# One attention and mixture-of-experts layer on one core: a wide row maximum, aggregated norms applied by ScalarE, ranks one element later

## The chip, the core and the metric

The kernel runs on 1 core of one Trainium2 chip. The metric is the device time of one execution in microseconds; of several runs the median counts, and less is better.

## What is computed

The input x has 8 elements of 512 rows by 256 columns, the context 8 elements of 1024 keys by 192 columns. The layer is, cut to what matters:

```python
def _layernorm(x, axis=-1, eps=1e-05):
    m = jnp.mean(x, axis=axis, keepdims=True)
    v = jnp.var(x, axis=axis, keepdims=True)
    return (x - m) / jnp.sqrt(v + eps)

# attention: 8 heads of 64, softmax over 1024 keys
sim = jnp.einsum('bihd,bjhd->bhij', q, k) * SCALE
attn = jax.nn.softmax(sim, axis=-1)
out = jnp.einsum('bhij,bjhd->bihd', attn, v)
x = x + jnp.tanh(g_xattn[0]) * attention(_layernorm(x), ctx)
# feed-forward: a gate picks 2 of 8 experts for each row, one shared expert for all rows
topk_w, topk_idx = jax.lax.top_k(softmax(xn @ gate_w.T), 2)
x = x + jnp.tanh(g_ffn[0]) * (experts(xn, topk_idx, topk_w) + shared(xn))   # xn = _layernorm(x)
```

The softmax needs the largest score of each row before the exponentials, and the experts need, for each row, its place (its rank) among the rows of the same expert.

## The kernel before, in words

The program is written engine by engine, each with its own order of work; semaphores tie the engines together. After a prologue the **attention phase** goes through the 8 elements b = 0 to 7. An element has 4 windows w, one for each pair of heads, and a window has 16 steps t: 8 blocks of 128 keys for each of its two heads. A step (`score_step`, L1291 to L1302, and `pv_step`, L1304 to L1317) is on TensorE two score matmuls, three matmuls of probabilities and values for the step three earlier, and one matmul for the row maximum of the pair that comes next; on ScalarE two exponentials of the scores (`probs`, `p_hi`, L641 and L643); on GpSimd (POOL) one difference (`p_lo`, L486), which `pv_step` needs three steps later. Steps are written (w, t) below. Around these, each engine's `element` function puts other work at fixed steps, by a table of constants at the end of the file (`T_MS`, `T_OUT` and so on). A constant is a step, and whatever stands at a step is issued behind the step's own work on that engine. Each engine works strictly in its own order.

**Row maximum.** `max_scores` (L1267) writes 128 rows by 512 keys into one half of the two-bank PSUM tile `psMS`, and the halves alternate: while VectorE reduces one (`row_max`, L935, into `mhalf`), TensorE fills the other. After the eight halves of a head, L938 joins the two half maxima into `mcol`. TensorE turns that column into rows (`max_to_row`, L1281, at step 6 for the second head of a pair and at step 14 for the first head of the next pair), and VectorE writes them into the head's q tile (`max_row`, L945). The head's first score matmul, at step 8 or at step 0 of the next window, waits for that write (`m_row`).

**Norm ahead of the attention, for the next element.** In window 0 VectorE takes `bn_stats` of four tiles (`T_BN`), then seven operations of 128 x 4 form mean and variance (`tile_sums`, `tile_variances`), POOL forms the power -1/2 (`rstd_of`, L467, at (0, 11)), and VectorE applies both to four tiles of 128 x 256 (`tile_normal`, L778, at (1, 0) and (1, 10)).

**Norm behind the attention, for the element before.** The same with `x1_stats` (L785), `x1_sums`, `x1_variances` in window 1, `rstd2_of` (L521) on POOL at (1, 11) and `x1_normal` (L810) on VectorE at (1, 13) and (2, 0).

**Softmax sums.** VectorE copies the sums of a head (`sums_out`, L955), SyncE spreads them over the partitions by DMA, VectorE takes the reciprocal (`sums`, L962, at (0, 5) or step 6 of other windows), SyncE sends it to DRAM and back to all rows, and POOL multiplies (`norm_pair`, L479, at (0, 9), or step 10 of other windows). Four products of `out_product` (L1288) with `wo` follow at (0, 12) to (0, 15); the first waits for the last `norm_pair` of the element before.

**Routing.** Gate product at (3, 3), `route` on VectorE at (3, 4) to (3, 10) (it ends with `mask`, L864), `rank_product` (L1379, L1382) on TensorE at (3, 10), which waits for `mask`, then `slots_read` and `slots` on VectorE. POOL scatters the row numbers by eight indirect DMAs (`scatter`, L498) in window 0 of the element after the next, two at each of steps 0, 1 and 2, and one at 12 and 13.

After the attention comes a **tail** (last element's out product, norm, gate and ranks, mixed with the shared expert for the first rows: `first_product`, L1415, `second_product`, L1424, Relu on ScalarE, L710, in `hidden`), then 72 expert tiles, then the sums and the stores. SyncE's DMA queue loads the weights of shared and routed experts in the last window, ahead of the last `spread_sums`.

## Time and profile before

| | us |
|---|---|
| median of 3 runs | 1620.53 (1620.01 to 1621.76) |
| the profiled execution | 1612.06 |
| its span, first to last instruction | 1610.3 |
| attention phase, first score matmul (45.2) to last (1132.2) | 1087 |
| mean granted TensorE clock, share of full speed | 0.978 |

How to read it: the profile is of one execution, and 1.8 us of its time lie outside the span. An engine's busy time says nothing about which wait counts; where TensorE's matmuls start behind one another it shows next to no idle time, since the end of a matmul is modelled: one of 512 columns is drawn 0.40 long, and the next starts 0.23 behind it. A true gap in front of a matmul is therefore about 0.17 longer than its idle time.

### The profile page before, as it was taken

How to read it: one execution, taken by the hardware profiler on the slowest of the kernel's cores; microseconds unless marked ns; L12 is line 12 of the kernel's file. 1: busy time of each engine (PE TensorE's matmuls, PEld its weight loads, DVE VectorE, ACT ScalarE, POOL GpSimd, SP SyncE). 2: the span in 40 equal slices, each digit the busy share in tenths (PEclk: the TensorE clock that was granted, in tenths of full speed). 3: DMA queues.
4: the chain of work that ended last, by engine and by line, in shares of the span. 5: the costliest groups of instructions: out<-in, count | busy, mean ns of one | idle time of the engine just before them, and what ended most of it. 6: DMA issues, size and time to landing. Idle time of an engine off the chain costs nothing.

```text
span 1610.3 us, 21633 instructions
## 1 busy us (share of the span) xinstructions
PE 1488.0 (92%) x6137; PEld 1094.0 (68%) x6137; DVE 1008.4 (63%) x1828; ACT 846.5 (53%) x1566; POOL 985.7 (61%) x845
## 2 busy tenths in 40 slices
PE   4999999999999999999999999999687999999978
PEld 2677767766776777777676777767464777777745
DVE  6787788778777788877877777686141222222244
ACT  2777667657666866765676576577211222222211
POOL 3578567667776767777686677768312666544300
PEclk8999999999999999999999999999798999999999
DMA  4122113112211311311131131112961222221173
GB/s 131 27 60 60 27 44 95 40 27 75 64 28 40 99 34 33 86 53 27 47 92 40 27 86 41 27 46 80 275 228 39 65 65 64 66 65 64 53 235 114
DMA packets 78591, 115.53 MB, mean 72 GB/s; under 512 B 19844, under 2 KB 54148, under 8 KB 78224
## 3 DMA queue, kind: packets, MB, share of 16 engines
q1 hardware_dynamic: 67632, 90.74, 19.5%
q0 software_dynamic: 8992, 18.96, 3.8%
q10 hardware_dynamic: 1856, 4.47, 1.1%
q8 instruction: 56, 0.92, 0.3%
q14 instruction: 55, 0.45, 0.1%
HBM read 62.18 MB, written 26.65 MB: 55 GB/s over the span
## 4 chain that ended last, share of the span: by engine, by line
POOL 33%; PE 32%; issue 25%; DVE 6%; DMA 2%; ACT 1%; POOLq 0%; SPq 0%; DVEq 0%; ACTq 0%
POOL p_lo L486 28%; PE bank L1466 8%; PE bank L1484 8%; PE psMS L1424 3%; POOL ids_dram L498 3%; PE bank L1415 3%; PE bank L1475 2%; DVE mhalf L935 2%; DMA dens<-denp 1%; PE bank L1458 1%; PE bank L1301 1%; PE psMS L1275 1%; POOL oT L479 1%; PE bank L1240 1%; PE bank L1302 1%
## 5 line engine op out<-in xcount | busy, mean ns | idle before, releaser
L486 POOL TENSOR_TENSOR p_lo<-probs,p_hi 128x512 fp32r<-128x512 f32 x512 | 662.5, 1307 | 320.8 <-ACT p_hi L643 315.1
L641 ACT ACTIVATE probs<-bank 128x512 f32<-128x512 f32 x512 | 307.5, 601 | 221.3 <-PE bank L1302 211.4
L935 DVE TENSOR_REDUCE mhalf<-psMS 128x1 f32<-128x512 f32 x512 | 346.9, 684 | 106.5 <-PE psMS L1275 99.7
L643 ACT ACTIVATE p_hi<-bank 128x512 fp32r<-128x512 f32 x512 | 305.1, 596 | 0.0
L1301 PE MATMUL bank<-q,k 128*128 128x512 f32 x512 | 230.1, 449 | 35.5 <-DVE q L945 35.0
L1275 PE MATMUL psMS<-k,q 128*128 128x512 f32 x512 | 207.5, 407 | 4.4 <-DVE k L916 2.2
L1315 PE MATMUL bank<-p_hi,v_hi 128*128 128x512 f32 x512 | 205.2, 401 | 2.4 <-POOL p_lo L486 2.0
L1317 PE MATMUL bank<-p_lo,v_hi 128*128 128x512 f32 x512 | 204.5, 399 | 0.0
L1302 PE MATMUL bank<-q,k 128*128 128x512 f32 x512 | 204.0, 399 | 0.0
L1316 PE MATMUL bank<-p_hi,v_lo 128*128 128x512 f32 x512 | 202.8, 396 | 0.0
L1301 PEld LDWEIGHTS bank<-q,k 128*128 128x128 f32 x512 | 97.5, 190 | 83.4 <-DVE q L945 54.5
L1169 DVE TENSOR_TENSOR hid<-bank,b1r 128x512 f32<-128x512 f32 x72 | 49.8, 692 | 153.1 <-PE bank L1475 144.3
L560 POOL DMA_INDIRECT y_dram<-ys,id_i x72 | 70.7, 982 | 115.2 <-DVE ys L1177 112.8
L1466 PE MATMUL bank<-w,xsT 128*128 x288 | 137.4, 600 | 2.4 <-DVE hid L1169 1.8
L1484 PE MATMUL bank<-w,hidT 128*128 x576 | 136.4, 380 | 1.2 <-ACT hidT L734 0.9
L1275 PEld LDWEIGHTS psMS<-k,q 128*128 128x128 f32 x512 | 97.9, 191 | 39.0 <-issue 18.1
L1315 PEld LDWEIGHTS bank<-p_hi,v_hi 128*128 128x128 f32 x512 | 97.2, 190 | 31.1 <-POOL p_lo L486 9.1
L1302 PEld LDWEIGHTS bank<-q,k 128*128 128x128 f32 x512 | 97.5, 190 | 24.0 <-issue 7.4
L734 ACT ACTIVATE hidT<-bank 128x512 f32<-128x512 f32 x72 | 43.0, 597 | 134.4 <-PE bank L1484 134.4
L1316 PEld LDWEIGHTS bank<-p_hi,v_lo 128*128 128x128 f32 x512 | 97.3, 190 | 22.7
L1484 PEld LDWEIGHTS bank<-w,hidT 128*128 128x128 f32 x576 | 103.8, 190 | 13.0 <-issue 1.8
L1317 PEld LDWEIGHTS bank<-p_lo,v_hi 128*128 128x128 f32 x512 | 96.9, 189 | 22.9
(191 smaller groups left out, 2243.2 us busy)
## 6 DMA issues: line engine op xcount, KB each, us to landing
k<-k SPq DMA_DIRECT2D x64, 256.0 KB, 3.7
q<-q SPq DMA_DIRECT2D x64, 128.0 KB, 2.3
denp<-rden_dram SPq DMA_DIRECT2D x64, 128.0 KB, 2.8
w<-y_dram SPq DMA_DIRECT2D x16, 512.0 KB, 8.8
xb<-in_x SPq DMA_DIRECT2D x8, 512.0 KB, 4.2
x_dram<-xb SPq DMA_DIRECT2D x8, 512.0 KB, 3.7
xn_dram<-xn SPq DMA_DIRECT2D x8, 512.0 KB, 5.0
xn2T_dram<-xn2T SPq DMA_DIRECT2D x8, 512.0 KB, 2.8
```

The lines of the kernel that those rows point to most:

```text
L486: nc.gpsimd.tensor_tensor(p_lo[:, n % NP, :], probs[:, n % NB, :], p_hi[:, n % NP, :].bitcast(F32), ALU.subtract).then_inc(p_lo_ok, 1)
L641: nc.scalar.activation(probs[:, n % NB, :], psS[n % 2], ACT.Exp, scale=SCALE).then_inc(exp_done, 1)
L643: nc.scalar.activation(p_hi[:, n % NP, :], psS[n % 2], ACT.Exp, scale=SCALE).then_inc(p_hi_ok, 1)
L935: nc.vector.reduce_max(mhalf[:, h % 2, half, t:t + 1], psM[j % 2], AX.X).then_inc(mx_done, 1)
L1275: nc.tensor.matmul(psM[j % 2], q2[p % 2][e][:, 0, t * P:t * P + P], k2[p % 2][e][:, 0, KEYS * half:KEYS * half + KEYS], start=True, stop=T ...
L1301: nc.tensor.matmul(psS[n % 2], k[:, 0, cols], q[:, 0, :], start=True, stop=False)
L1302: nc.tensor.matmul(psS[n % 2], k[:, 1, cols], q[:, 1, :], start=False, stop=True).then_inc(s_full, 1)
L1315: nc.tensor.matmul(psO[h % 2][:], hi, p_hi[:, n % NP, :], start=(c == 0), stop=False)
L1316: nc.tensor.matmul(psO[h % 2][:], lo, p_hi[:, n % NP, :], start=False, stop=False)
L1317: nc.tensor.matmul(psO[h % 2][:], hi, p_lo[:, n % NP, :], start=False, stop=(c == CC - 1)).then_inc(pv_done, 1)
L1466: last = nc.tensor.matmul(psH[:], xsT[:, c, :], w12[:, bass.ds(e, 1), c * FF:c * FF + FF].rearrange("p a f -> p (a f)"), start=(c == 0), s ...
L1484: last = nc.tensor.matmul(psY[:, 0:D], hidT[:, f, :], w12[:, bass.ds(e, 1), at:at + D].rearrange("p a d -> p (a d)"), start=(f == 0), stop ...
```

## The change

It does five things. (1) `max_scores` issues both halves of 1024 keys back to back at every other step, and one `row_max` reduces all 1024 columns straight into the column of `mcol`; the joining operation is gone, and the next pair of matmuls waits until that maximum is taken. (2) Mean and variance come from one `bn_aggr` a tile; POOL adds eps ahead of the power; VectorE forms -mean x rstd (`tile_shift`, `x1_shift`), and ScalarE applies scale and bias as one activation a tile. (3) The steps of these parts move. (4) `rank_product`, `slots_read`, `slots` and the scatters of an element are done in window 0 of the element after the next; the last two elements' at the end. (5) Steps of the softmax sums move: `T_SUM`, `T_DEN`, `T_NORM`.

```diff
             def rstd_of(var_sem, rstd_sem, b):
                 pool.wait_ge(var_sem, b + 1)
-                nc.gpsimd.tensor_tensor(rstd[:], vare[:], minus_half[:], ALU.pow).then_inc(rstd_sem, 1)
+                need(pool, xn_ok, b * TT)
+                nc.gpsimd.tensor_scalar(rstd[:], mean[:, :, 1], EPS, None, ALU.add).then_inc(rstd_sem, 1)
+                pool.wait_ge(rstd_sem, 2 * b + 1)
+                nc.gpsimd.tensor_tensor(rstd[:], rstd[:], minus_half[:], ALU.pow).then_inc(rstd_sem, 1)
...
-                        if w == 0 and b > 1:
-                            for n in range(2 * TT):
-                                if t == T_SCATTER[n]:
-                                    scatter(b - 2, n)
+                        if (w, t) in T_SCATTER and b > 1:
+                            scatter(b - 2, T_SCATTER.index((w, t)))
...
-                nc.gpsimd.tensor_tensor(rstd2[:], vare2[:], minus_half[:], ALU.pow).then_inc(b_rstd, 1)
+                need(pool, b_xn, b * TT)
+                nc.gpsimd.tensor_scalar(rstd2[:], mean2[:, :, 1], EPS, None, ALU.add).then_inc(b_rstd, 1)
+                pool.wait_ge(b_rstd, 2 * b + 1)
+                nc.gpsimd.tensor_tensor(rstd2[:], rstd2[:], minus_half[:], ALU.pow).then_inc(b_rstd, 1)
...
+                        if (w, t) in T_XN and not last:
+                            tile_normal(b + 1, T_XN.index((w, t)))
+                        if (w, t) in T_XN2 and not first:
+                            x1_normal(b - 1, T_XN2.index((w, t)))
...
+            def tile_normal(b, t):
+                act.wait_ge(ln_shift, b + 1)
+                need(act, xt_full, b * DCH)
+                need(act, ctx_lo_ok, 2 * b)
+                nc.scalar.activation(xn[:, t, :], xb[b % 3][:, t, :], ACT.Identity, bias=shift1[:, t:t + 1],
+                                     scale=rstd[:, t:t + 1]).then_inc(xn_ok, 1)
+
+            def x1_normal(b, t):
+                act.wait_ge(b_shift, b + 1)
+                need(act, b_xt, b * DCH)
+                need(act, xn2_out, 16 * b)
+                nc.scalar.activation(xn2[:, t, :], xb[b % 3][:, t, :], ACT.Identity, bias=shift2[:, t:t + 1],
+                                     scale=rstd2[:, t:t + 1]).then_inc(b_xn, 1)
 
...
+            for t in range(TT):
+                tile_normal(0, t)
...
             hidden(0)
+            for t in range(TT):
+                x1_normal(BATCH - 1, t)
             hidden(1)
...
-                nc.vector.tensor_tensor(mean[:], stats[:, :, 1], stats[:, :, 4], ALU.add).then_inc(ln_stat, 1)
-                nc.vector.tensor_tensor(gap[:], stats[:, :, 1], stats[:, :, 4], ALU.subtract).then_inc(ln_stat, 1)
-                nc.vector.tensor_tensor(vare[:], stats[:, :, 2], stats[:, :, 5], ALU.add).then_inc(ln_stat, 1)
...
+                for t in range(TT):
+                    last = nc.vector.bn_aggr(mean[:, t, :], stats[:, t, :])
+                last.then_inc(ln_var, 1)
+
+            def tile_shift(b):
+                dve.wait_ge(ln_rstd, 2 * b + 2)
+                dve.wait_ge(ln_var, b + 1)
+                need(dve, xn_ok, b * TT)
+                nc.vector.scalar_tensor_tensor(shift1[:], mean[:, :, 0], -1.0, rstd[:], ALU.mult, ALU.mult).then_inc(ln_shift, 1)
...
+            def x1_stats(b, t):
+                dve.wait_ge(x1_sb, b * TT + t + 1)
+                nc.vector.bn_stats(stats2[:, t, :], xb[b % 3][:, t, :]).then_inc(b_stat, 1)
...
             def row_max(b, p, j):
-                n = (b * PAIRS + p) * 2 * KH * TT + j
-                h, t, half = 2 * p + j // (KH * TT), j // KH % TT, j % KH
-                if j % (KH * TT) == 0:
+                n = (b * PAIRS + p) * 2 * TT + j // KH
+                h, t = 2 * p + j // (KH * TT), j // KH % TT
+                if j % KH:
+                    return
+                if t == 0:
                     need(dve, m_full, b * HEADS + h - 1)
                 dve.wait_ge(ms_full, n + 1)
-                nc.vector.reduce_max(mhalf[:, h % 2, half, t:t + 1], psM[j % 2], AX.X).then_inc(mx_done, 1)
-                if j % (KH * TT) == KH * TT - 1:
-                    dve.wait_ge(mx_done, n + 1)
-                    nc.vector.tensor_tensor(mcol[:, h % 2, :], mhalf[:, h % 2, 0, :], mhalf[:, h % 2, 1, :], ALU.max
-                                            ).then_inc(mcol_ok, 1)
+                nc.vector.reduce_max(mcol[:, h % 2, t:t + 1], psMS[:], AX.X).then_inc(mx_done, 1)
 
...
-                        if w == 3 and t == T_RANK + 1 and not first:
+                        if w == 0 and t == T_RANK + 1 and b > 1:
+                            slots_read(b - 2)
+                        if last and w == 3 and t == WIN - 2:
                             slots_read(b - 1)
...
-                        if w == 3 and t == T_SLOTS and not first:
+                        if w == 0 and t == T_SLOTS and b > 1:
+                            slots(b - 2)
+                        if last and w == 3 and t == WIN - 1:
                             slots(b - 1)
...
             def max_scores(b, p, j):
 
-                n = (b * PAIRS + p) * 2 * KH * TT + j
-                e, t, half = j // (KH * TT), j // KH % TT, j % KH
+                n = (b * PAIRS + p) * 2 * TT + j // KH
+                e, t = j // (KH * TT), j // KH % TT
+                if j % KH:
+                    return
                 pe.wait_ge(q_twice, 32 * (b * PAIRS + p) + 32)
                 pe.wait_ge(k_lo_ok, 4 * (b * PAIRS + p) + 4)
-                need(pe, mx_done, n - 1)
-                nc.tensor.matmul(psM[j % 2], q2[p % 2][e][:, 0, t * P:t * P + P], k2[p % 2][e][:, 0, KEYS * half:KEYS * half + KEYS],
-                                 start=True, stop=True).then_inc(ms_full, 1)
+                need(pe, mx_done, n)
+                for half in range(KH):
+                    last = nc.tensor.matmul(psM[half], q2[p % 2][e][:, 0, t * P:t * P + P],
+                                            k2[p % 2][e][:, 0, KEYS * half:KEYS * half + KEYS], start=True, stop=True)
+                last.then_inc(ms_full, 1)
 
             def max_to_row(b, h):
-                pe.wait_ge(mcol_ok, b * HEADS + h + 1)
+                pe.wait_ge(mx_done, TT * (b * HEADS + h + 1))
                 ps = job("m", h // 2, h % 2, m_row, b * HEADS + h + 1)
                 nc.tensor.matmul(ps[0:TT, :], mcol[:, h % 2, :], ident_r[:].unsqueeze(1).broadcast_to([P, TT, P]),
                                  start=True, stop=True).then_inc(m_full, 1)
...
-                        if w == 3 and t == T_RANK and not first:
+                        if w == 0 and t == T_RANK and b > 1:
+                            rank_product(b - 2)
+                        if last and w == 3 and t == WIN - 3:
                             rank_product(b - 1)
...
 T_Q, T_K, T_MS, T_MB, T_MA = 0, (1, 2), 5, 6, 14
-T_O, T_O7, T_O0, T_DEN, T_NORM, T_OUT, T_RES = 4, 3, 16, (5, 6), (9, 10), (12, 13, 14, 15), 14
-T_BN, T_LN, T_RSTD, T_XN, T_XT = (7, 8), 9, 11, (0, 10), (3, 5)
-T_BN2, T_LN2, T_RSTD2, T_XN2, T_YT = (3, 5), 7, 11, ((1, 13), (2, 0)), (10, 12)
-T_GATE, T_GEXP, T_ROUTE, T_RANK, T_SLOTS = 3, 5, (4, 6, 7, 8, 9, 10), 10, 13
-T_SCATTER = (0, 0, 1, 1, 2, 2, 12, 13)
+T_O, T_O7, T_O0, T_SUM, T_DEN, T_NORM, T_OUT, T_RES = 4, 3, 16, 5, (7, 8), (11, 11), (12, 13, 14, 15), 14
+T_BN, T_LN, T_RSTD, T_SHIFT, T_XN, T_XT = (7, 8), 9, 10, 12, ((0, 13), (0, 14), (0, 15), (1, 0)), (3, 5)
+T_BN2, T_LN2, T_RSTD2, T_SHIFT2 = ((0, 13), (0, 14), (0, 15), (1, 0)), 3, 5, 8
+T_XN2, T_YT = ((1, 9), (1, 11), (1, 14), (2, 0)), (10, 12)
+T_GATE, T_GEXP, T_ROUTE, T_RANK, T_SLOTS = 3, 5, (4, 7, 8, 9, 11, 13), 4, 10
+T_SCATTER = ((0, 12), (0, 13), (0, 14), (0, 15), (1, 0), (1, 1), (1, 2), (2, 0))
 T_CTX_HI, T_CTX_LO = (8, 14), (9, 15)
 SUMMED_FIRST = (6, 7)
 

```

Three places in the orders that the engines now have. The first is POOL in window 0 of an element from the third on, from the eighth difference of the window to the scatters; before:

```order
L486 TENSOR_TENSOR p_lo<-probs,p_hi 128x512 x7
L479 TENSOR_TENSOR oT<-oT,denp 128x512
L486 TENSOR_TENSOR p_lo<-probs,p_hi 128x512 x2
L467 TENSOR_TENSOR rstd<-vare,minus_half 128x4
L486 TENSOR_TENSOR p_lo<-probs,p_hi 128x512
L498 DMA ids_dram<-ids,slot_i 34816x1
```

The change, same place, and on to the first scatters (`x15` ends with the difference of step 10):

```order
L485 TENSOR_TENSOR p_lo<-probs,p_hi 128x512 x15
L464 TENSOR_SCALAR rstd<-mean 128x4
L466 TENSOR_TENSOR rstd<-rstd,minus_half 128x4
L485 TENSOR_TENSOR p_lo<-probs,p_hi 128x512
L478 TENSOR_TENSOR oT<-oT,denp 128x512
L485 TENSOR_TENSOR p_lo<-probs,p_hi 128x512
L496 TENSOR_TENSOR mark<-minus_half 128x1
L497 DMA ids_dram<-ids,slot_i 34816x1
```

The product with `denp` that the out product at step 12 waits for stood behind the difference of step 9, two differences ahead of the power; now it stands behind the difference of step 11, with the eps addition and the power ahead of it.

The second is VectorE in window 1, from the last maximum of a pair's second head to that head's row write (`q<-bank,ident`); before:

```order
L935 TENSOR_REDUCE mhalf<-psMS 128x1
L785 BN_STATS stats<-xb 128x6 x2
L935 TENSOR_REDUCE mhalf<-psMS 128x1
L938 TENSOR_TENSOR mcol<-mhalf 128x4
L955 COPY denp<-bank 64x512
L935 TENSOR_REDUCE mhalf<-psMS 128x1
L785 BN_STATS stats<-xb 128x6 x2
L935 TENSOR_REDUCE mhalf<-psMS 128x1
L945 TENSOR_TENSOR q_11<-bank,ident 4x512
```

The change:

```order
L914 TENSOR_TENSOR k_01<-bank,k_01 64x512
L935 TENSOR_REDUCE mcol<-psMS 128x1
L801 BN_AGGR mean<-stats 128x2 x4
L935 TENSOR_REDUCE mcol<-psMS 128x1
L951 COPY denp<-bank 64x512
L941 TENSOR_TENSOR q_11<-bank,ident 4x512
```

Four operations of 512 columns and the joining have become two of 1024, and `bn_stats` has left this stretch.

The third is ScalarE in the tail, behind the two loads of biases; before:

```order
L715 DMA b2r<-in_b 128x2048
L710 ACTIVATE hT<-bank,bs1c 128x512 x8
L678 COPY xn2T<-bank 128x512 x2
L682 ACTIVATE esc<-logits 128x32
L710 ACTIVATE hT<-bank,bs1c 128x512 x8
```

The change:

```order
L735 DMA b2r<-in_b 128x2048
L730 ACTIVATE hT<-bank,bs1c 128x512 x4
L688 ACTIVATE xn<-xb,shift,rstd 128x256 x4
L730 ACTIVATE hT<-bank,bs1c 128x512 x4
L696 COPY xn2T<-bank 128x512 x2
L700 ACTIVATE esc<-logits 128x32
```

The four normalising activations of the last element stand ahead of the Relus of the second shared block.

## Rows read from the trace of the kernel before

**Rows 1.** Busy table of the page: engine, busy us, share of span, instructions.
```profile
PE 1488.0 (92%) x6137; PEld 1094.0 (68%) x6137; DVE 1008.4 (63%) x1828; ACT 846.5 (53%) x1566; POOL 985.7 (61%) x845
```

**Rows 2.** Timeline of TensorE, element 4, (0, 10) to (0, 12): start, us, operation.
```profile
610.61 0.40 PE L1301 MATMUL bank<-q,k 128*128 128x512 f32 x1
...
613.40 0.40 PE L1301 MATMUL bank<-q,k 128*128 128x512 f32 x1
...
614.80 1.89 PE L1288 MATMUL bank<-wo,oT 128*128 128x256 f32 x8
```

**Rows 3.** Waits: who waited for whom, us in total, times, longest.
```profile
DVE rdens L962 <- DMA dens<-denp: 39.4, 17, 15.2
PE bank L1301 <- DVE q L945: 35.0, 36, 3.2
PE bank L1379 <- DVE mask L864: 12.6, 7, 2.6
PE bank L1281 <- DVE mcol L938: 4.8, 7, 1.0
```

**Rows 4.** Timeline of TensorE, element 4, head start (2, 0) and ranks (3, 10).
```profile
657.92 0.50 PE L1301 MATMUL bank<-q,k 128*128 128x512 f32 x1 [1.57 <-DVE q L945]
...
711.24 0.29 PE L1379 MATMUL bank<-mask,earlier 128*128 128x40 f32 x1 [1.67 <-DVE mask L864]
```

**Rows 5.** Timeline of VectorE ahead of the head start (2, 0), element 4.
```profile
654.43 2.12 DVE L810 TENSOR_SCALAR xn<-xb,mean,rstd 128x256 f32<-128x256 f32 x2
656.47 0.68 DVE L935 TENSOR_REDUCE mhalf<-psMS 128x1 f32<-128x512 f32 x1
657.18 0.68 DVE L945 TENSOR_TENSOR q<-bank,ident 4x512 fp32r<-4x512 f32 x1
```

**Rows 6.** Windows: stretch, length, busy PE PEld DVE ACT POOL, PEclk, DMA share, GB/s.
```profile
290.68:294.09 3.41, 3.41 (x10) 2.63 (x9) 1.06 (x4) 1.06 (x2) 1.27 (x1) 0.50 0.00 0
...
939.22:942.63 3.41, 3.41 (x8) 2.09 (x7) 0.90 (x2) 1.09 (x2) 1.80 (x2) 0.50 0.02 5
```

**Rows 7.** Timeline of TensorE, element 2, (0, 8), (0, 9) and (0, 11).
```profile
326.94 0.50 PE L1301 MATMUL bank<-q,k 128*128 128x512 f32 x1 [3.25 <-DVE q L945]
...
328.60 0.63 PE L1301 MATMUL bank<-q,k 128*128 128x512 f32 x1
...
332.79 0.39 PE L1301 MATMUL bank<-q,k 128*128 128x512 f32 x1
```

**Rows 8.** Groups: operation, shapes, count | busy us, mean ns | idle before, releaser.
```profile
L935 DVE TENSOR_REDUCE mhalf<-psMS 128x1 f32<-128x512 f32 x512 | 346.9, 684 | 106.5 <-PE psMS L1275 99.7
...
L729 ACT COPY xsT<-bank 128x256 f32<-128x256 f32 x72 | 26.8, 372 | 110.5 <-PE bank L1458 110.5
...
L901 DVE TENSOR_TENSOR ctx<-xb,ctx_hi 128x1024 fp32r<-128x1024 f32 x1 | 1.2, 1215 | 0.0
```

**Rows 9.** Timeline of POOL, element 4, (0, 8) to (0, 11).
```profile
609.64 2.69 POOL L486 TENSOR_TENSOR p_lo<-probs,p_hi 128x512 fp32r<-128x512 f32 x2 [0.53 <-ACT p_hi L643]
612.29 1.31 POOL L479 TENSOR_TENSOR oT<-oT,denp 128x512 f32<-128x512 f32 x1
...
616.38 1.04 POOL L467 TENSOR_TENSOR rstd<-vare,minus_half 128x4 f32<-128x4 f32 x1 [0.29 <-DVE vare L771]
```

**Rows 10.** Groups on POOL: a short operation and the scatters.
```profile
L498 POOL DMA_INDIRECT ids_dram<-ids,slot_i x64 | 64.0, 1000 | 15.2 <-issue 15.0
...
L497 POOL TENSOR_TENSOR mark<-minus_half 128x1 f32<-128x1 f32 x8 | 1.6, 194 | 22.1 <-DVE slot_i L895 22.1
```

**Rows 11.** Timeline of TensorE in the prologue: maxima of the first head.
```profile
29.73 1.36 PE L1275 MATMUL psMS<-k,q 128*128 128x512 f32 x2 [0.28 <-DVE mhalf L935]
```

**Rows 12.** Timeline of ScalarE and POOL in the tail, second shared block.
```profile
1175.65 0.69 ACT L710 ACTIVATE hT<-bank,bs1c 128x512 f32<-128x512 f32 x1 [31.60 <-PE bank L1415]
...
1176.78 1.04 POOL L521 TENSOR_TENSOR rstd<-vare,minus_half 128x4 f32<-128x4 f32 x1 [15.28 <-DVE vare L802]
...
1177.37 0.69 ACT L710 ACTIVATE hT<-bank,bs1c 128x512 f32<-128x512 f32 x1 [1.03 <-PE bank L1415]
```

107 lines of the change are left out of this document (33 added, 74 removed).

## The prediction

> **What bounds the kernel now.** I read the busy table first, then TensorE's timeline through one element, then the table of waits, then the granted clock by stretches. The table shows TensorE busy for 92% of the span, VectorE, ScalarE and POOL for 53 to 63% [rows 1]. TensorE's timeline of element 4 has two score starts 2.79 us apart with two steps between them [rows 2]: twelve matmuls of 512 columns, one every 0.2325 us. In such steps nothing but the number of matmuls counts. So a change of VectorE's work matters in the attention only where TensorE stands and waits for it. The waits say where [rows 3]: 36 head starts waited 35.0 us in all for VectorE's row write, 7 rank products 12.6 us for `mask`, 7 turns of maxima 4.8 us for the joined column. Each true gap is 0.17 longer (0.40 drawn, 0.23 used), so these are 41.1, 13.8 and 6.0 us. The wait for `rdens`, 39.4 us, is VectorE's own; only its last one, 15.2 us, at the end of the attention, is on the path.
>
> Those waits have a second price. In some stretches of 3.4 us the granted clock is 0.50, which is 1.2 GHz of 2.4 [rows 6]; there are seven in the attention, the first and the last are shown. The first begins behind the longest head start, 3.25 us [rows 7]: that score starts at 326.94, the matmul of two score starts later is drawn 0.63 instead of 0.40 long, and the score three steps after the start comes 5.85 us later (326.94 to 332.79) instead of 3 x 1.395 = 4.19. Such a fall costs about 1.6 us, and the seven about 11. They stood behind the longest of the waits, both of those around 3 us among them, and behind none of the short ones.
>
> **What the change takes away.** VectorE is late at a head start because long operations stand ahead of the row write: at (2, 0) two normalising operations of 2.12 together, a maximum of 0.68, then the write of 0.68 [rows 5], and TensorE waits 1.57 [rows 4]. The normalising leaves VectorE, the joining goes, `bn_stats` moves off these steps. The ranks move a window later, when `mask` is long done (1.67 in element 4 [rows 4]); of their 13.8 the last element's 2.7 gain nothing, as the end of the attention there waits for the 15.2 of DMA in any case. Removed: 41.1 + 6.0 + 11.1 + 11 for the clock = **69 us**. I leave 1.5 for small waits at head starts that remain.
>
> **What it adds.**
> - *Out product at (0, 12).* This is the largest cost. In element 4 the differences of steps 8 and 9 end on POOL at 609.64 + 2.69 = 612.33 [rows 9]. Then come the difference of step 10 (1.27 and a handover, 613.70), eps (0.2, the nearest short operation [rows 10]), the power (1.04 [rows 9]) with handovers to 615.05, the difference of step 11 to 616.3, and only then `norm_pair`, 1.31 [rows 9], to 617.6. TensorE gets there from the score at 610.61 [rows 2] after steps 10, 11 and 12 of the new, uneven kind (five matmuls, seven, five: 1.16 + 1.63 + 1.16), at 614.56. It waits 3.1 us where the trace of before has the product at 614.80 without a wait [rows 2]. Elements 1 to 6: 18.6; the seventh, which has no power, 1.7; together 20.3. By the rows on the clock a wait of 3.1 is followed by a fall: 6 x 1.6 = 9.6. Bounds: no wait if POOL had its work a step earlier, 0; and 4 us each with falls at all seven, 39. I take 29.9.
> - *POOL in window 1.* Eps and power at (1, 5), `norm_pair` at (1, 11): 0.2 + 1.04 and 1.31 against about 1.5 us of lead that its differences have on TensorE. Net 2.5 in all; bounds 0 and 7 x 1.24 = 9.
> - *Prologue.* The first head's maxima no longer alternate: pairs of products of 1.36 with a wait of 0.28 [rows 11] become product, wide maximum, product. The wide maximum has no row. Its bounds are one and two of the 0.684 ones; 128 x 1024 took 1.215 elsewhere on VectorE [rows 8], the value I take. A pair then takes 1.22 + two slow products of 0.53 + handovers, about 2.4 against 1.64, for eight pairs with some cover: 4.5 (0 to 6).
> - *Tail.* The four activations stand ahead of the second block's Relus, and wait for POOL's power, which ends at 1176.78 + 1.04 [rows 12], then the shift and four times 0.37 to 0.69 (a 128 x 256 copy [rows 8], a 128 x 512 Relu [rows 12]). The Relu now at 1177.37 starts about 3 us later, and the third product with it: 3 (0 to 5).
>
> At nothing I cost: the wide maxima themselves, one per 2.79 us [rows 2], of which product and maximum take some 1.9, so the lead left is 0.85 (if it goes, each costs its excess); ranks' five products and three slot operations at (0, 4) to (0, 10), on engines with a plain step's slack; the eight scatters of 1.00 us [rows 10], now one a step and beside steps that out, q and k products lengthen (if they weren't covered, 8 us an element would be late); ScalarE's eight activations an element, 0.37 to 0.69 each against 1.09 of work in a 1.395 step; four `bn_aggr` instead of seven short operations; later reciprocals, which only take VectorE's own waits. Between these, steps stay 2.79 a pair.
>
> **The sum.** Costs 29.9 + 2.5 + 4.5 + 3 + 1.5 = 41.4; gains 69. The profiled execution falls from 1612.06 by 27.6 to 1584.5. It lies 0.5% under the median of the runs shown (1620.53), so on that scale I say **1593 us**, 1.7% less.
>
> **Rivals.**
> *The wide maximum delays every head start.* The row write of VectorE now stands behind one maximum of 1.22 instead of 0.68 (with the copy of a head's sums between them in the order). From the end of the turn of maxima to the score that needs the row there is one step; by my count 0.1 to 0.65 us of it are left. If the products, their handover or the copy take half a microsecond more, the write comes late at all 64 heads, each by about 0.55: 35 us, the time is 1628, slower than before. It decides when the row write ends behind the last matmul of step 7 or 15. For it: the thin lead, and that TensorE already waits on VectorE at 36 head starts though VectorE is busy for only 63% [rows 1, 3]. Against it: the rows behind those waits show the normalising operations, which go [rows 5]. The Trainium skill, "Perfetto Trace Analysis", section "Optimizing Scalar/DVE Operations", says that where VectorE isn't saturated but makes bubbles on other engines, breaking its instructions up may let work finish sooner. By that rule the merging of two maxima into one would be the wrong way here; by the row of 1.215 against two of 0.684, and with the joining gone, it shortens VectorE's chain. I follow the row: chance 0.10.
>
> *The out product's wait draws no clock falls, or is a step shorter.* Against it: both waits of that length that I know had one. For it: there are only two. Then 9.6 less, 1583; with the whole wait gone it would be 1563. 0.15.
>
> *The activations come late.* Those at (1, 9), (1, 11), (1, 14), (2, 0), and (0, 13) to (1, 0), need power and shift first, and whatever exponential stands behind a waiting activation is late too, and POOL's difference behind it. Two waits of 1 us an element, 14 us: 1607. Against it: three or more steps lie between power and first activation. 0.13.
>
> *VectorE stays late.* The change would not do what it says: other operations at the same steps (q and k copies, transposes) keep half of the head-start waits, 20.5 us: 1614. Against it stands again what the rows show ahead of the wait [rows 5]. 0.08.
>
> **How the numbers follow.** The forecast has 0.52, with its own range of 1586 to 1600; the rivals 0.10, 0.15, 0.13 and 0.08; 0.02 is for nothing at all. A measurement of this kernel tells about 0.2% from no change, 3.2 us. Faster: 0.52 + 0.15 + 0.13 and 0.05 of the fourth, 0.85. Same: the rest of the fourth and the 0.02, 0.05. Slower: 0.10. The range takes in the forecast, the second and third rival, and the upper bounds of the small costs: 1574 (half of the out product's cost gone) to 1614. Outside lie the first rival, the end of the second, half of the fourth.
>
> **What would show it.** In the new profile the waits for VectorE's `q` should be under 5 us in all, those for `mask` and the column gone but for the last element; a wait of about 3 us in front of the first `out_product` matmul of elements 1 to 6, released by POOL's product with `denp`; a stretch of clock 0.50 behind each; the wide maximum at 1.2 us; the rank products without a wait in window 0; an attention about 35 us shorter (69 less 1.5, 29.9 and 2.5). I am wrong if the out product doesn't wait (the POOL step failed), if head starts still wait (the VectorE step failed), or if plain steps are no longer 2.79 a pair (something I called covered is not).

## The result and the profile after

The change runs in 1578.37 us, median of 4 runs (1576.73 to 1581.29), against 1620.27 for the kernel before, timed beside it: ratio 0.9745, 95% interval 0.9726 to 0.9764, so 41.9 us less. The forecast was 1593, with a range of 1574 to 1614. The profiled executions are 1612.06 before and 1578.85 after, 33.2 us apart. The profiled one of before is 8.2 us shorter than the median of its own runs, that of after is not; the sum of the prediction was made against the profiled one and is compared with the 33.2 here.

The busy line of the page after, for [rows 1]:

```profile
PE 1468.6 (93%) x6137; PEld 1093.0 (69%) x6137; DVE 871.2 (55%) x1412; ACT 875.8 (56%) x1630; POOL 984.7 (62%) x861
```

VectorE lost 137 us of work, ScalarE gained 29; TensorE, with the same 6137 matmuls, is drawn busy 19 us less. The waits after, for [rows 3]:

```profile
DVE rdens L958 <- DMA dens<-denp: 31.8, 12, 21.4
PEld bank L1284 <- POOL oT L478: 21.7, 7, 3.3
PE bank L1284 <- POOL oT L478: 18.7, 7, 2.9
PEld bank L1297 <- DVE q L941: 7.9, 25, 0.5
PE psMS L1270 <- DVE mcol L935: 5.6, 4, 1.4
PE bank L1311 <- POOL p_lo L485: 5.0, 14, 0.6
PE bank L1277 <- DVE mcol L935: 1.3, 1, 1.3
```

The matmuls of head starts no longer wait for VectorE's row write; what is left is seen in weight loads alone, half a microsecond at most. `mask` is not in the list any more. The waits for `mcol` stand in the prologue, which is taken up below. In the place of `mask` stands `out_product` (L1284): 7 waits, 18.7 us in all. VectorE's wait for `dens`, the first row of [rows 3], has a longer worst case, 21.4 instead of 15.2.

The place of the new wait, element 4, POOL's timeline (start, us, operation):

```profile
597.84 1.29 POOL L485 TENSOR_TENSOR p_lo<-probs,p_hi 128x512 fp32r<-128x512 f32 x1 [0.23 <-ACT p_hi L643]
599.11 0.23 POOL L464 TENSOR_SCALAR rstd<-mean 128x4 f32<-128x4 f32 x1
599.42 1.04 POOL L466 TENSOR_TENSOR rstd<-rstd,minus_half 128x4 f32<-128x4 f32 x1
600.45 1.25 POOL L485 TENSOR_TENSOR p_lo<-probs,p_hi 128x512 fp32r<-128x512 f32 x1
601.67 1.25 POOL L478 TENSOR_TENSOR oT<-oT,denp 128x512 f32<-128x512 f32 x1
```

and TensorE's:

```profile
598.79 0.39 PE L1297 MATMUL bank<-q,k 128*128 128x512 f32 x1
...
599.71 0.39 PE L1313 MATMUL bank<-p_lo,v_hi 128*128 128x512 f32 x1
602.97 1.99 PE L1284 MATMUL bank<-wo,oT 128*128 128x256 f32 x8 [2.87 <-POOL oT L478]
```

Difference, eps, power, difference, then the product with `denp`, which ends at 602.92; TensorE has been ready since 599.94. That is 3.0 of true wait, where 3.1 was worked out.

Where the 33.2 come from, by stretches of the two traces:

| stretch | before | after | difference | forecast |
|---|---|---|---|---|
| start to first score | 45.2 | 52.7 | +7.5 | +4.5 |
| first to last score | 1087.0 | 1036.3 | -50.7 | -35.1 |
| last score to first expert tile | 101.5 | 112.0 | +10.5 | +3 |
| expert tiles to the end | 376.6 | 376.1 | -0.5 | 0 |
| span | 1610.3 | 1577.1 | -33.2 | -27.6 |

Taken two steps at a time (the maxima make odd and even steps uneven), the attention's steps that became longer add up to 33.4 us, 26.4 of them at (0, 12) and 2.9 at (1, 8). The others became 84.1 shorter, the moved rank products counted in: 22.0 at the ranks, from (3, 10) to (3, 13) and less the 2.6 at their new place, 16.3 around the head start (0, 8), 16.4 around (1, 8) with the turn of the column ahead of it, 18.2 around (2, 0).

The prologue has three parts: the normalising activations, 0.7; the maxima, 4.2; and the clock. TensorE's timeline there:

```profile
29.58 1.19 PE L1270 MATMUL psMS<-k,q 128*128 128x512 f32 x2 [1.41 <-DVE mcol L935]
32.18 1.19 PE L1270 MATMUL psMS<-k,q 128*128 128x512 f32 x2 [1.41 <-DVE mcol L935]
...
44.80 0.63 PE L1255 MATMUL bank<-wv,ctx_hi 128*128 128x512 f32 x1
```

Pairs are 2.60 apart, 1.64 in [rows 11]. The value products behind them are still drawn 0.63 long at 44.80, at a granted clock of 0.50 (1.2 GHz); in the trace of before the same products are drawn 0.39 from 39.05 on, at a granted clock of 1.00. That makes 2.0 of the 2.6 that are left; the other 0.5 stands in front of the product at 44.24, which waits longer for VectorE's row write. How long the clock stays low here differs between executions: with the same prologue the first score came at 50.2 us in e9 and at 54.7 in e12, with 13.65 and 27.31 us at 0.50 (20.48 in the change, 10.24 before).

The end, VectorE's timeline; before:

```profile
1152.33 0.20 DVE L962 RECIPROCAL rdens<-dens 128x8 f32<-128x8 f32 x1 [15.15 <-DMA dens<-denp]
```

The change:

```profile
1094.92 0.68 DVE L951 COPY denp<-bank 64x512 f32<-64x512 f32 x1 [0.52 <-PE bank L1313]
1116.99 0.20 DVE L958 RECIPROCAL rdens<-dens 128x8 f32<-128x8 f32 x1 [21.39 <-DMA dens<-denp]
```

and TensorE's:

```profile
1124.88 6.67 PE L1422 MATMUL psMS<-ws,hT 128*128 128x256 f32 x16 [18.57 <-DVE acc L1081]
...
1145.99 3.70 PE L1413 MATMUL bank<-sT,ws 128*128 128x512 f32 x8 [3.20 <-ACT hT L730]
```

The reciprocal of the last sums comes 28.0 us behind the last score (1088.97); before, 20.2 behind it (1132.16). Further on a product of the second shared block waits 3.2 us for a Relu, as the normalising activations stand ahead of that Relu on ScalarE; nothing waited there before [rows 12].

### The profile page after: what moved, and what is told of

The parts are those of the page before. It is cut to its first block and busy times, and to the rows that moved or that the text cites. A ratio compares the mean times of both kernels' runs of the same rounds, so it can differ in the third digit from the quotient of the medians.

```text
span 1577.1 us, 21081 instructions
## 1 busy us (share of the span) xinstructions
PE 1468.6 (93%) x6137; PEld 1093.0 (69%) x6137; DVE 871.2 (55%) x1412; ACT 875.8 (56%) x1630; POOL 984.7 (62%) x861
## 3 DMA queue, kind: packets, MB, share of 16 engines
q1 hardware_dynamic: 67632, 90.74, 20.2%
## 5 line engine op out<-in xcount | busy, mean ns | idle before, releaser
L935 DVE TENSOR_REDUCE mcol<-psMS 128x1 fp32r<-128x1024 f32 x256 | 313.3, 1224 | 163.7 <-PE psMS L1270 160.6
L1297 PE MATMUL bank<-q,k 128*128 128x512 f32 x512 | 224.8, 439 | 0.6
L1298 PE MATMUL bank<-q,k 128*128 128x512 f32 x512 | 202.4, 395 | 0.0
L1270 PE MATMUL psMS<-k,q 128*128 128x512 f32 x512 | 163.2, 400 | 7.9 <-DVE mcol L935 5.6
L1311 PEld LDWEIGHTS bank<-p_hi,v_hi 128*128 128x128 f32 x512 | 96.3, 188 | 36.9 <-POOL p_lo L485 16.3
L1270 PEld LDWEIGHTS psMS<-k,q 128*128 128x128 f32 x512 | 97.0, 191 | 32.8 <-issue 11.1
L1482 PEld LDWEIGHTS bank<-w,hidT 128*128 128x128 f32 x576 | 103.8, 190 | 13.0 <-issue 1.8
```

Source lines behind the costliest of these rows:

```text
L935: nc.vector.reduce_max(mcol[:, h % 2, t:t + 1], psMS[:], AX.X).then_inc(mx_done, 1)
L1270: last = nc.tensor.matmul(psM[half], q2[p % 2][e][:, 0, t * P:t * P + P], k2[p % 2][e][:, 0, KEYS * half:KEYS * half + KEYS], start=True, ...
L1297: nc.tensor.matmul(psS[n % 2], k[:, 0, cols], q[:, 0, :], start=True, stop=False)
L1298: nc.tensor.matmul(psS[n % 2], k[:, 1, cols], q[:, 1, :], start=False, stop=True).then_inc(s_full, 1)
L1311: nc.tensor.matmul(psO[h % 2][:], hi, p_hi[:, n % NP, :], start=(c == 0), stop=False)
L1482: last = nc.tensor.matmul(psY[:, 0:D], hidT[:, f, :], w12[:, bass.ds(e, 1), at:at + D].rearrange("p a d -> p (a d)"), start=(f == 0), stop ...
```

## The experiments

The kernel before was timed again with each group of four experiments, and each group ran on another chip: 1624.56 us with e1 to e4, 1612.42 with e5 to e8, 1609.69 with e9 to e12. It was 1620.27 beside the change. So ratios compare within a group; across groups, and with the change, the traces are compared, span by span.

**e1: the product with `denp` one step earlier.**

```diff
-T_O, T_O7, T_O0, T_SUM, T_DEN, T_NORM, T_OUT, T_RES = 4, 3, 16, 5, (7, 8), (11, 11), (12, 13, 14, 15), 14
+T_O, T_O7, T_O0, T_SUM, T_DEN, T_NORM, T_OUT, T_RES = 4, 3, 16, 5, (7, 8), (10, 11), (12, 13, 14, 15), 14
```

> The change, with norm_pair in window 0 at step 10 instead of 11, so that it stands ahead of eps, power and the difference of step 11. If the out product waits because of what stands ahead of norm_pair on POOL, the product with denp ends about 2.6 us earlier, the wait at (0, 12) falls from 3.1 to about 0.5 in each of elements 1 to 6, the falls of the clock behind it go too, and the run is 20 to 26 us faster than the change: about 1555. Rival: denp comes back from DRAM so late that POOL stands at step 10 and the differences behind it come late; then under 10 us are gained and the differences show new waits.

1564.41 us, 0.9625 of before [0.9609, 0.9641]. The steps from (0, 12) on shrink by 17.4, the attention by 15.2; the end gives 2.0 back. The wait of `out_product`, in the waits of this kernel:

```profile
PE bank L1284 <- POOL oT L478: 7.3, 7, 1.4
POOL oT L478 <- DMA denp<-rden_dram: 30.9, 14, 21.0
```

The wait is 7.3 instead of 18.7, so POOL's order made it. The falls of the clock are gone with it: this trace has none in the attention, the change has three. That makes up the 17.4: 11.4 of wait and about 6 of clock. What remains is the rival in small: POOL now waits for `denp` at 14 places instead of 8. Less than forecast, as the product can't start before the row is back from DRAM.

**e2: the sums of the pair before the last, early.**

```diff
-if t % CC == T_SUM and w * WIN + t > 2 * CC:
+if t % CC == (4 if last and w == 3 and t < CC else T_SUM) and w * WIN + t > 2 * CC:
...
-if t == T_DEN[w > 0] and not (first and w == 0):
+if t == (6 if last and w == 3 else T_DEN[w > 0]) and not (first and w == 0):
```

> The change, with the sums of the pair before the last (last element, window 3 only) copied at step 4 and their reciprocal at step 6, as in the kernel before. Theory: the later reciprocal holds SyncE's queue, so the weight loads start 5 us later against the last score (4.6 us ahead of it instead of 9.7), and the last sums, queued behind the loads, land that much later; undone, 5 to 8 us are gained. Rival: the last sums land late (21.4 us instead of 15.2) because of other transfers at that place, the scatters for one; then under 2 us.

1575.49 us, 0.9705 [0.9689, 0.9722]. The weight loads start 6.31 us ahead of the last score, 4.56 in the change, 9.73 before; the reciprocal of the last sums comes 26.2 behind it instead of 28.0. So the later reciprocal is 1.8 of the 5.2 us; the theory was too large by three. The rest of the lead went another way: before, TensorE waited 2.7 us for `mask` and ran at half clock for 3 us between the start of the loads and the last score. The change removes both, and the loads run on behind the attention instead of beside those waits; e7 and e12, which move only the ranks with their slots and scatters, bear this out below. The span is 3.4 us shorter than the change's, and 2.9 of it lie in the attention at (0, 12), where two of six waits came with a fall of the clock instead of three. At the end the out product starts 2.3 us sooner, but half a microsecond of it is left, as a part of the second block ran at the lower clock.

**e3: the experts' loads behind the last sums.**

```diff
-            load_experts(0, 3, 0)
             spread_sums(BATCH - 1, PAIRS - 1)
+            load_experts(0, 3, 0)
```

> The change, with the loads of the first three experts issued behind the last spread_sums instead of ahead of it. If those loads are what the last sums queue behind, dens lands 3 to 8 us after its issue instead of 21.4, and 12 to 18 us are gained at most. If the shared weights and x tiles ahead of it are the cause, or the experts' weights then come late for the first expert tile, under 4 us are gained.

1591.86 us, 0.979 [0.9773, 0.9807], so slower than the change. VectorE's timeline:

```profile
1115.38 0.20 DVE L958 RECIPROCAL rdens<-dens 128x8 f32<-128x8 f32 x1 [14.32 <-DMA dens<-denp]
1137.98 0.88 DVE L1081 SCALAR_TENSOR_TENSOR acc<-psMS,tg,acc 128x256 f32<-128x256 f32 x2 [22.39 <-DMA acc<-x_dram]
```

The sums come 7.1 us sooner; but `acc`, now issued behind the experts, comes so late that VectorE, and the shared block behind it, waits 22.4 us for it. The end is 8.0 us longer than in the change. The other 5.6 us by which the span is longer lie in the attention, 4.6 of them at (0, 12), where five of six waits came with a fall of the clock instead of three.

**e4: two Relus ahead of the normalising activations.**

```diff
             hidden(0)
-            for t in range(TT):
-                x1_normal(BATCH - 1, t)
             hidden(1)
...
                     nc.scalar.activation(hT[:, f, :], psF1[f % F1B][:], ACT.Relu, bias=bs1c[:, f:f + 1]).then_inc(h_sb, 1)
+                    if n == 1 and f == 1:
+                        for t in range(TT):
+                            x1_normal(BATCH - 1, t)
```

> The change, with the four normalising activations of the tail behind the second Relu of the second shared block instead of ahead of the first. Theory: TensorE's wait of 3.2 us for a Relu in the second block goes, and the transposes of the normalised rows come no later than the end of that block: 3 us gained. Rival: the wait turns up in front of the transposes or of the third and fourth Relu, within 1 us of the change.

1577.96 us, 0.9712 [0.9695, 0.9728]. The turn of the normalised rows stands 57.3 us behind the last score instead of 60.1, and the end 484.9 instead of 488.1. The 3 us are there; in the attention this run lost 2.9 to the clock at (0, 12).

**e5: the change with narrow maxima.** `row_max`, `max_scores` and `max_to_row` as before the change:

```diff
-                nc.vector.reduce_max(mcol[:, h % 2, t:t + 1], psMS[:], AX.X).then_inc(mx_done, 1)
+                nc.vector.reduce_max(mhalf[:, h % 2, half, t:t + 1], psM[j % 2], AX.X).then_inc(mx_done, 1)
+                if j % (KH * TT) == KH * TT - 1:
+                    dve.wait_ge(mx_done, n + 1)
+                    nc.vector.tensor_tensor(mcol[:, h % 2, :], mhalf[:, h % 2, 0, :], mhalf[:, h % 2, 1, :], ALU.max
+                                            ).then_inc(mcol_ok, 1)
```

> The change without its wide maximum: maxima of 512 columns in alternating halves and the joining operation, as in the kernel before; all else as in the change. Theory by the rows: the prologue gets back 4 to 7 us (pairs 1.64 us apart instead of 2.60, and less time at half clock), and in the attention VectorE's chain in front of a head start is longer by the joining, so small waits for the column come back, 2 to 8 us; in all within 5 us of the change. Rival, breaking up lets work finish sooner: the attention gets shorter as well, 8 us or more faster in all.

1591.71 us, 0.9857 [0.983, 0.9885]. The prologue is 6.8 shorter (45.95), the attention 18.0 longer, 13.0 of it at (1, 6) and (1, 7). The waits there:

```profile
PE bank L1296 <- DVE q L944: 8.3, 22, 0.8
PE bank L1276 <- DVE mcol L937: 6.8, 6, 1.2
```

The theory had the sign, not the size, 18.0 for 2 to 8; the rival had the wrong sign: with narrow maxima the attention is longer. VectorE does 512 operations of 0.688 us and 64 joinings instead of 256 of 1.224, and the column and the row write are late again. At (2, 0) nothing comes back, so what the change gained there does not need the wide maximum.

**e6: the wide maximum alone in the kernel before** (the same edit, the other way).

> The kernel before with the wide maximum alone. Theory: the wait for the joined column (6.0 us) and part of the waits at head starts go (the row write stands behind less work), the prologue loses 4 to 7 us: between 15 us faster and 3 us slower than before. Rival (the slower one of the prediction): a maximum of 1.22 us ahead of the row write delays the head starts further, by about half a microsecond each, 15 us or more slower than before.

1603.53 us, 0.9941 [0.992, 0.9962]. The waits in front of head starts fall, those for `mask` grow:

```profile
PE bank L1380 <- DVE mask L863: 21.8, 7, 3.4
PE bank L1302 <- DVE q L942: 14.0, 18, 3.1
PE psMS L1275 <- DVE mcol L936: 13.0, 19, 1.4
```

Against [rows 3] head starts gain 21.0 us, and the ranks lose 9.2 of waits (18.4 with the falls of the clock, which now stand behind all seven of them): in the order of before the routing's operations, which end in `mask`, take turns with maxima on VectorE; in element 4 one of 1.20 us stands among the last of them. That this is the reason was not tried by itself. So the wide maximum is worth 9 us alone (6 to 13 by the interval), with its largest gain, 14.2 us, ahead of (1, 8): the waits that it shortens outweigh those that it lengthens or adds.

**e7: the later ranks alone in the kernel before.**

```diff
-if w == 3 and t == T_RANK and not first:
-    rank_product(b - 1)
+if w == 0 and t == 4 and b > 1:
+    rank_product(b - 2)
+if last and w == 3 and t == WIN - 3:
+    rank_product(b - 1)
...
-T_SCATTER = (0, 0, 1, 1, 2, 2, 12, 13)
+T_SCATTER = ((0, 12), (0, 13), (0, 14), (0, 15), (1, 0), (1, 1), (1, 2), (2, 0))
```

(and `slots_read`, `slots` and the look-up of the scatters' steps as in the change.)

> The kernel before with the ranks, their slots and the scatters in window 0 of the element after the next, and nothing else. Theory: the waits for mask (13.8 us) go and with them three or four falls of the clock behind them (1.6 us each): 13 to 20 us faster than before. Rival: the rank products and the eight scatters at steps 12 of window 0 and on cost as much where they now stand, on TensorE or on POOL ahead of the differences: under 8 us.

1581.16 us, 0.9797 [0.9772, 0.9822]: 31 us, more than either theory. In the trace the attention is 33.8 shorter, 21.4 of it at the ranks, net of the moved products (13.8 of waits, and the falls of the clock behind them), and 12.3 around the head start (0, 8), which nobody expected. There VectorE's timeline of the kernel before, element 2, the one of [rows 7], reads:

```profile
325.54 0.20 DVE L962 RECIPROCAL rdens<-dens 128x8 f32<-128x8 f32 x1 [3.21 <-DMA dens<-denp]
325.66 0.64 DVE L935 TENSOR_REDUCE mhalf<-psMS 128x1 f32<-128x512 f32 x1
326.21 0.67 DVE L945 TENSOR_TENSOR q<-bank,ident 4x512 fp32r<-4x512 f32 x1
```

and that of e7 at the same place:

```profile
319.13 0.19 DVE L960 RECIPROCAL rdens<-dens 128x8 f32<-128x8 f32 x1
319.24 0.64 DVE L933 TENSOR_REDUCE mhalf<-psMS 128x1 f32<-128x512 f32 x1
319.79 0.67 DVE L943 TENSOR_TENSOR q<-bank,ident 4x512 fp32r<-4x512 f32 x1
```

The row write was late because the reciprocal ahead of it in VectorE's order waited 3.2 us for `dens`. Its two transfers of 2 KB were issued 15.3 and 15.9 us into the element in both kernels; the reciprocal started at 21.1 in before and 18.05 in e7, where six scatters no longer come ahead of them. No normalising stood ahead of this head start. That the scatters delay `dens` is the likely reading: element 1 of before, which has no scatters, has its reciprocal 17.8 us into the element without a wait, and elements 2 to 7, which have them, wait 0.3 to 3.2 us. It is not shown, as the scatters were not moved without the ranks, and not the whole, as three elements of e7 still wait 0.6 to 0.8.

At the end this kernel loses 4.0 us. The last element's rank product no longer waits (2.7 us before), so the weight loads start only 6.17 us ahead of the last score instead of 9.73, and the reciprocal of the last sums comes 26.2 behind it (1097.91) instead of 20.2:

```profile
1124.09 0.20 DVE L960 RECIPROCAL rdens<-dens 128x8 f32<-128x8 f32 x1 [20.34 <-DMA dens<-denp]
```

**e8: e1 to e4 together.**

> The change with the first four edits together: norm_pair at step 10, the last pair's sums early, the last sums ahead of the experts' loads, two Relus ahead of the normalising activations. If each removes its own wait they add up, but the second and third act on the same transfer: 20 to 26 for the out product, 12 to 20 for the end of the attention, 3 for the Relus: 1530 to 1545. If they hide behind each other, 1550 or more.

1560.69 us, 0.9672 [0.9646, 0.9698], above the 1530 to 1545 by which the gains add up. The attention is 17.3 shorter than in the change; the end keeps the fault of e3, the out product 46.8 us behind the last score instead of 42.4.

**e9: the biases later.** ScalarE's two DMA issues (`b1r`, `b2r`) go from ahead of `hidden(0)` to behind `hidden(1)`:

```diff
-            act.dma_start(b1r[:], b1.rearrange("e f -> (e f)").partition_broadcast(P)
-                          .rearrange("p (e f) -> p e f", f=FF)).then_inc(bias_in, 16)
-            act.dma_start(b2r[:], b2.rearrange("e d -> (e d)").partition_broadcast(P)
-                          .rearrange("p (e d) -> p e d", d=D)).then_inc(bias_in, 16)
             hidden(0)
             for t in range(TT):
                 x1_normal(BATCH - 1, t)
             hidden(1)
+            act.dma_start(b1r[:], b1.rearrange("e f -> (e f)").partition_broadcast(P)
+                          .rearrange("p (e f) -> p e f", f=FF)).then_inc(bias_in, 16)
+            act.dma_start(b2r[:], b2.rearrange("e d -> (e d)").partition_broadcast(P)
+                          .rearrange("p (e d) -> p e d", d=D)).then_inc(bias_in, 16)
```

> The change, with the two loads of biases (3 MB, issued by ScalarE 0.7 us ahead of the last sums) moved behind the second shared block. Theory: the 21.4 us that the last sums take to land are made of everything in flight at that time, the biases among it; without them dens lands 6 us or more earlier and 5 to 10 us are gained. Rival: only what stands ahead of the sums on SyncE's own queue holds them up; then dens lands as before and under 2 us are gained.

1569.69 us, 0.9743 [0.9721, 0.9764] on a chip where before took 1609.69. In the trace:

```profile
1107.54 0.20 DVE L958 RECIPROCAL rdens<-dens 128x8 f32<-128x8 f32 x1 [10.27 <-DMA dens<-denp]
```

10.27 instead of 21.39, and the first expert tile 101.6 us behind the last score instead of 112.0: 10.4 gained at the end. The span is 8.6 shorter than that of the change. The attention is 4.2 longer, as all six waits at (0, 12) came with a fall of the clock. By the ratio it would be no gain at all; the trace decides for the theory, and the ratio shows what comparing across chips is worth.

**e10: e1, e2, e4 and e9 together.**

> The change with norm_pair at step 10, the last pair's sums early, two Relus ahead of the normalising activations, and the biases later; the experts' loads stay ahead of the last sums. By the first runs, 0.9625 of before for the first edit, and 0.4, 0.3 per cent for the next two, and what the biases give: 0.950 to 0.956 of before. If the edits at the end of the attention hide behind one another, 0.957 to 0.961.

1543.47 us, 0.9587 [0.9575, 0.96]: the best of all, 66 us under the kernel before of its group. By the ratio that is the second case, in which the edits hide behind one another. The traces don't show it: the attention is 1018.5, 17.8 shorter than in the change, with no fall of the clock, and from the last score to the end it is 15.5 shorter, where e2, e4 and e9 by themselves gave 0.5, 3.2 and 10.3. The first expert tile comes 97.0 behind the last score.

**e11: e10 with the experts' loads behind the last sums and behind both loads of `acc`.**

> The same, with the loads of the first three experts behind the last sums and behind the two loads of acc. In the run with them ahead of acc the sums landed 7 us earlier and the load of acc took the gain back, 13.3 us instead of 4.5. Theory: with acc ahead of the experts both are early: 5 to 10 us faster than the run with four edits. Rival: the experts then come late for the first expert tile, and it is no faster.

1552.2 us, 0.9644 [0.9631, 0.9656], slower than e10. VectorE's and TensorE's timelines:

```profile
1079.76 0.20 DVE L959 RECIPROCAL rdens<-dens 128x8 f32<-128x8 f32 x1 [3.20 <-DMA dens<-denp]
1092.56 0.88 DVE L1082 SCALAR_TENSOR_TENSOR acc<-psMS,tg,acc 128x256 f32<-128x256 f32 x2 [12.59 <-DMA acc<-x_dram]
```

```profile
1129.62 9.53 PE L1414 MATMUL bank<-sT,ws 128*128 128x512 f32 x16 [6.61 <-DMA sT<-xn2T_dram]
```

The sums come after 3.2 us, and VectorE then waits 12.6 for `acc`. That is no loss yet: the out product stands 28.6 us behind the last score, 31.2 in e10. Behind it `sT` of the third block, queued behind three more experts, stops TensorE for 6.6 us, and the first expert tile comes 103.8 behind the last score instead of 97.0. In e10 the sums came after

```profile
1083.25 0.20 DVE L959 RECIPROCAL rdens<-dens 128x8 f32<-128x8 f32 x1 [7.84 <-DMA dens<-denp]
```

With the other runs VectorE's wait for the last sums makes a table (e8, e10 and e11 also have e1 and e4):

| ahead of the last sums | experts and biases | biases alone | experts alone | neither |
|---|---|---|---|---|
| without the edit of e2 | 21.39 (the change) | 14.32 (e3) | 10.27 (e9) | not run |
| with it | 19.59 (e2) | 12.77 (e8) | 7.84 (e10) | 3.20 (e11) |

Both hold the sums up. The experts cost 7.1 and 6.8 beside the biases and 4.6 without them, the biases 11.1 and 11.8 beside the experts and 9.6 without them. So with one gone the other may cost a little less; the runs differ by more than a us here without such a cause (22.46 in e4, 21.39 in the change), so how the two combine stays open. The Trainium skill, "DMA: Bandwidth & Descriptors", section "Queues, rings and completion order", says that each DMA engine takes turns between the queues that have work for it. The trace agrees: the biases are on ScalarE's queue and the sums on SyncE's, and with the biases later the wait falls from 21.39 to 10.27 (e9).

**e12: the change with the ranks back** (the edit of e7, the other way, with `T_ROUTE` of before).

> The change, with ranks, slots, route and scatters at their steps of before. If the move of the ranks is worth in the changed kernel what it was alone (2.0 per cent of the time before), this is 25 to 35 us slower than the change: 0.990 to 0.997 of before. If VectorE, without its normalising work, has mask ready in time, the wait at the rank product is shorter than 1.8 us and the loss is under 15 us: below 0.984. With the wide maximum alone in the kernel before, the wait for mask grew, which speaks for the first.

1598.13 us, 0.9919 [0.9905, 0.9932]. The attention is 28.6 longer than in the change, 26.8 of it at (3, 10) and (3, 11):

```profile
PE bank L1373 <- DVE mask L864: 16.7, 7, 2.6
```

So the ranks are worth moving with VectorE relieved as well (28.6 us of the attention, 33.8 alone; the span is 24.7 longer). The scatters are back ahead of `dens` here, and the head start (0, 8) loses nothing by it: its row write now stands ahead of the reciprocal. The end turns back as well: the weight loads start 8.62 us ahead of the last score (1119.58) instead of 4.56, and the reciprocal of the last sums comes 22.9 behind it instead of 28.0:

```profile
1142.43 0.20 DVE L960 RECIPROCAL rdens<-dens 128x8 f32<-128x8 f32 x1 [17.92 <-DMA dens<-denp]
```

## Why the prediction was right or wrong

**What held.** The sign, and where the kernel is bound. The time lies in the range, but outside the forecast's own 1586 to 1600, and several steps were off in both directions. (The lower end of the range was called half of the out product's cost; half of 29.9 from 1593 is 1578, not 1574.) The new wait at the out product came at 3.0 us in element 4 against 3.1 worked out from POOL's rows and the new order [rows 9], and e1 takes most of it away by moving that one operation. The Relu's wait was 3.2 against 3, the wide maximum 1.224 against 1.215 [rows 8], the prologue's maxima 4.2 against 4.5. The rival by which the wide maximum delays every head start fell: e5 and e6 both show the wide one shortening these waits. The rule of the Trainium skill, "Perfetto Trace Analysis", section "Optimizing Scalar/DVE Operations", says that where VectorE isn't saturated, breaking up what makes bubbles on other engines may let work finish sooner. In the attention of e5 it did not: it was 18.0 us longer. In e6, the other way round, the wait for `mask` did grow by 9.2 with the wide maximum.

**The gain was under-sized:** 67.5 was forecast (69 less 1.5), the steps show 84.1. Of the 16.6 between them 6.2 are at the ranks (22.0 against 11.1 and 4.7 for three falls of the clock): the last element's 2.7 was left out, though the attention did get shorter by it, and an eighth fall, at 1127 behind that wait, was not counted (the end took as much back, see below). 5.9 are at head starts and columns (57.8 against 41.1 + 6.0 + 6.3 - 1.5), the rest in small steps.

**A cause was wrong behind a right number.** "VectorE is late at a head start because long operations stand ahead of the row write" fits (2, 0) and (1, 8), not (0, 8): there it was the reciprocal waiting for `dens`, and `dens`, by the likely reading, for scatters (e7). At (1, 8) it is the narrow maxima with their joining, as e6 gains 14.2 there and e5 loses 13.0. At (2, 0), where e5 loses nothing, the normalising is what is left of the change and what [rows 5] show; it was never moved alone, so this is argued, not shown. The prediction put the later reciprocals at nothing, as they "only take VectorE's own waits"; but what stands behind a waiting operation on VectorE waits as well, and here that was the row write.

**The clock falls were over-sized for this execution.** A fall with each of six out products was forecast, 9.6 us. In the trace of the change it fell in elements 1 to 3, and not in 4 to 6 with waits of the same 3 us; it cost about 5.9 (step (0, 12) and the one behind it, 2.9, 1.6 and 1.4 longer than in element 4). In windows of element 1, TensorE's out products ran at 0.50, that is 1.2 GHz:

```profile
199.80:203.80 4.00, 3.99 (x9) 3.20 (x10) 0.17 (x1) 0.00 (x0) 1.18 (x1) 0.50 0.02 4
```

The clock was 0.68 and 0.57 there in elements 2 and 3, and 1.00 in 4 to 6. Other runs had the fall in other elements, two times in e2 and all six in e9: over the seven traces with this wait, 29 of 42. In e1, e8, e10 and e11, where at most 1.4 us of it are left, the clock fell nowhere in the attention. So "a wait of 3.1 is followed by a fall" holds more often than not, and six, three or none is luck of the execution; the rival that said "no clock falls" was half right. The trace of before could have warned: the prediction has falls behind the longest waits and "behind none of the short ones", but of its seven waits of 1.57 to 1.58 us at (2, 0) two were followed by a fall, and a longer one, 1.94 at (0, 8) in element 3, was not. (The fall behind the head start at 326.94 is the second of the seven; the first, at 290.68, is behind a wait for `mask` of 1.68.) In the prologue a longer stretch at half clock was not foreseen at all (2.0 of the 7.5).

**The end failed as a step.** "The end of the attention there waits for the 15.2 of DMA in any case" treats this as a fixed wait. It isn't: the last sums are issued when the attention ends, and land behind loads issued when the pair before is done. What shortens the time between the two makes the last sums meet more of these loads. The ranks that left the last window are most of it: moved alone they make the reciprocal 6.0 later behind the last score (e7), put back 5.2 sooner (e12). The later reciprocal of the pair before adds 1.8 (e2). In all the reciprocal came 7.9 later behind the last score, Relus cost 3.2, and the term was 10.5 instead of 3. That also answers for the 2.7 of the last element: they were gained in the attention and lost again here, so that they "gain nothing" came true, though not because the wait is fixed.

In all the misses of both signs partly cancel: 16 more gained in the attention, 7.5 and 3 more lost outside, 5.6 in the sum. That the sum came so close is in part luck. The further 8.7 between the profiled executions and the medians have no trace: the kernel before took 1609.69 to 1624.56 us in median from one chip to the next. The falls of the clock are the part of it that is seen to vary between executions (runs of the change at mean clock 0.979 took 1576.73 and 1577.89, that at 0.975 took 1581.29; and of 33 other executions of the kernel before those at 0.980 took 1607 to 1610, those at the 0.978 of the profiled one 1611 to 1613, and those at 0.974 took 1625). But no second trace of the kernel before shows how many falls it had, and the clock of its four executions beside the change is not on record. That stays open.

## What to carry to other kernels

An operation that waits for a DMA held up what stood behind it on its engine, here the row write: look for the releaser of the operation ahead of the late one, not only for its length. The small transfer that ends a stage landed late here by the large loads in flight, on its own queue and on the other; before a stage is shortened, ask which transfers were hidden beside it, and move those nobody needs yet (here the biases) rather than those that the next step waits for (`acc`, `sT`). When an order table is rewritten, place first the operations that the bound engine waits for, as in e1 and e4. With e2 and e9, four edits of a few lines, that took the span from 1577.1 to 1541.4 us.

## What the runs showed that was not expected

- VectorE waited 3.20, 10.27, 14.32 and 21.39 us for two transfers of 2 KB, by which large loads were in flight, on either queue.
- Equal waits of about 3 us at the same place came with a fall of the granted clock to 1.2 GHz in 29 of 42 cases, from two to all six in a run; in the four traces with 1.4 us or less left there, in none.
- One maximum of 128 x 1024 took 1.224 us, two of 128 x 512 took 1.376; the 0.15 is little, but the wide one was worth 18 us of the attention in the changed kernel (e5).
